# Third hop of a graph kernel: gathers by pointers into the stored list sums, and list groups staged earlier

## The diff under test

`c2_rows`, its 50 zero fills and the 44 scatters into it are gone. While the list is gathered, VectorE computes for every first-hop row a pointer: the place in `c2_list_rows` at which that row's segment ends, or ABSENT (`find_pointers`, 40 pieces, one per dense slot; four small matmul groups help). One store writes them to `pointers`. In stage B GpSimd gathers one 4-byte pointer per listed edge (`point`) where it scattered a tile; stage C gathers its rows from `c2_list_rows` by these, rows without a pointer being skipped and their weight set to zero (`w3`). The list's first two groups are staged right behind the totals, and the group past the last, which was gathered and never read, is no longer staged.

The diff, cut to its core:

```diff
     assert all(kept_window(d)[1] <= (D_OFFS[d - 1] if d > 0 else D_UNIT - FOUR) - STEP for d in range(KEPT_STEPS))
-    ZERO_FILLS = TILES // G
...
     c1_dram = nc.dram_tensor("c1_rows", (REAL * P, D), f32).ap()
-    c2_dram = nc.dram_tensor("c2_rows", (CROWS, D), f32).ap()
     c2_list_dram = nc.dram_tensor("c2_list_rows", (CROWS, D), f32).ap()
+    pointer_dram = nc.dram_tensor("pointers", (SLOTS * P, 1), i32).ap()
     list_dram = nc.dram_tensor("listed_edges", (P * TILES, FIELDS), f32).ap()
     keys_out_dram = nc.dram_tensor("keys_out", (SLOTS * P,), f32).ap()
...
         eps = sb("eps", [P, 1])
-        zeros = sb("zeros", [P, RPP * D])
...
         gather_idx = [sb(f"gather_idx{k}", [P, Q], i32) for k in range(3)]
-        scatter_idx = [sb(f"scatter_idx{k}", [P, Q], i32) for k in range(2)]
+        scatter_idx = sb("scatter_idx", [P, G], i32)
+        pointers = [sb(f"pointers{k}", [P, Q], i32) for k in range(2)]
+        c2_row = sb("c2_row", [P, SLOTS], i32)
+        w3 = sb("w3", [P, SLOTS])
...
                 load_ahead(dense, 1)
                 if a > 0:
                     store_u(a - 1, 1)
-                zero_c2(a)
 
             each_a_step(step_a)
...
             for l in range(1, LIST_ALL):
                 if l == 2:
 
...
-                    for k in range(3):
-                        if zeroed < ZERO_FILLS:
-                            zero_c2(zeroed)
-                            zeroed += 1
-            assert zeroed == ZERO_FILLS
             store_behind(list_step(LIST_ALL - 1), 0)
+            sp.wait_ge(pointers_ready, 1)
+            sp.dma_start(pointer_dram.rearrange("(h p c) o -> p h (c o)", h=2, c=P), src_i[:, :, :]).then_inc(pointers_stored, 16)
 
...
+            sp.wait_ge(keys2_loaded, 16 * (n_groups - FIRST_GROUPS + B_STEPS + 1))
             load_keys2(0, G, 0, C_TILE)
...
-            for g in range(FIRST_GROUPS + 1):
+            for g in range(FIRST_GROUPS):
                 list_group(g, g % 4)
             n_groups = group_count(pool)
             with pool.Fori(FIRST_GROUPS, n_groups) as g:
-                list_group(g + 1, FIRST_GROUPS % 4)
+                list_group(g, FIRST_GROUPS % 4)
...
-            def scatter_c2(q, k, staged, copied):
-                if staged is not None:
-                    pool.wait_ge(scatter_staged, staged)
-                    limit(CROWS)
-                pool.wait_ge(sum_copied, copied)
-                limit(CROWS)
-                scatter(c2_dram[:, :], sums[:, q, :], scatter_idx[k][:, q:q + 1], c2_scattered[q // 2])
+            def point(q, k):
+                gather(pointers[k][:, q:q + 1], pointer_dram, gather_idx[k][:, q:q + 1], pointers_in[q // 2])
 
             for half in range(2):
                 pool.wait_ge(halves_stored[half], 16 * A_STEPS)
-                limit(CROWS)
-            pool.wait_ge(rows_ready, 16 * (ZERO_FILLS + Q))
-            limit(CROWS)
+                limit(REAL * P)
+            pool.wait_ge(rows_ready, 16 * Q)
+            limit(REAL * P)
             for q in range(Q):
                 gather_b(q, 0, A_STEPS + 1 if q == 0 else None, TILES, c1_dram)
+            pool.wait_ge(pointers_stored, 16 * 15)
+            limit(REAL * P)
             for b in range(B_STEPS):
                 e = TILES + Q * b
                 for q in range(Q):
                     if b + 1 < B_STEPS or q < G:
                         gather_b(q, (b + 1) % 2, A_STEPS + b + 2 if q == 0 else None, e + q + 1, c1_dram)
-                    scatter_c2(q, b % 2, b + 1 if q == 0 else None, e + q + 1)
+                    point(q, b % 2)
             with pool.Fori(FIRST_GROUPS, n_groups) as g:
                 e = TILES + G * g
+                pool.wait_ge(gather_staged, A_STEPS + B_STEPS + 1 + G * (g - FIRST_GROUPS))
+                limit(REAL * P)
+                for q in range(G):
+                    point(q, B_STEPS % 2)
                 for q in range(G):
                     gather_b(q, B_STEPS % 2, A_STEPS + B_STEPS + 1 + G * (g - FIRST_GROUPS) + q + 1, e + q + 1, c1_dram)
-                    scatter_c2(q, B_STEPS % 2, B_STEPS + G * (g - FIRST_GROUPS) + q + 1, e + q + 1)
 
 
             C_TILE = TILES + G * n_groups
             C_STAGED = A_STEPS + B_STEPS + 1 + G * (n_groups - FIRST_GROUPS)
-            for q in range(G):
-                pool.wait_ge(c2_scattered[q], 32 * B_STEPS + (32 * (n_groups - FIRST_GROUPS) if q < 2 else 0))
+            for half in range(2):
+                pool.wait_ge(u_stored[half], 16 * A_STEPS)
                 limit(CROWS)
             for half in range(2):
-                pool.wait_ge(u_stored[half], 16 * A_STEPS)
+                pool.wait_ge(halves_stored[half], 16 * (A_STEPS + B_STEPS) + (16 * (n_groups - FIRST_GROUPS) if half == 0 else 0))
                 limit(CROWS)
 
             def gather_c(n, k):
@@ -975,14 +967,14 @@
                 limit(CROWS)
                 pool.wait_ge(summed, C_TILE + n - G + 1)
                 limit(CROWS)
...
+                gather(rows_in[k][:, :].bitcast(i32), c2_list_dram.bitcast(i32), gather_idx[2][:, k:k + 1], gathered[k])
...
 
-            def copy_sum(e, bank, k, stores=None, scatters=None):
+            def copy_sum(e, bank, k, stores=None):
                 act.wait_ge(summed, e + 1)
                 if stores is not None:
                     until(act, halves_stored[k // G], stores)
-                if scatters is not None and k % 2 == 0:
-                    until(act, c2_scattered[k // 2], scatters)
                 act.copy(sums[:, k, :], ps_sum[bank][:, 0:D]).then_inc(sum_copied, 1)
 
...
                         pe.wait_ge(listed_copied, A_STEPS)
+                        pe.wait_ge(sum_copied, TILES)
                         pe.matmul(ps_u[0][:, 0:SLOTS], ones[:, :], active[:, :], start=True, stop=True)
+                        for h in range(2):
+                            pe.matmul(ps_sum[0][:, h * P:(h + 1) * P], active[:, h * P:(h + 1) * P], below[:, :], start=True, stop=True)
+                            pe.matmul(ps_sum[0][:, SLOTS + h * P:SLOTS + (h + 1) * P], active[:, h * P:(h + 1) * P], upto_tile[:, 0, 0:P],
+                                      start=True, stop=True)
                         for h in range(2):
                             last = pe.matmul(ps_list[:, SLOTS + h:SLOTS + h + 1], active[:, h * P:(h + 1) * P], ones[:, 0:1],
                                              start=True, stop=True)
@@ -1540,8 +1532,17 @@
                     if l == LIST0 - 1 and q == 1:
                         pe.wait_ge(totalled, 1)
                         for h in range(2):
-                            last = pe.matmul(ps_u[1][:, 0:SLOTS], totals_bc[:, h, :], upto_tile[:, h, :],
-                                             start=h == 0, stop=h == 1)
+                            pe.matmul(ps_u[1][:, 0:SLOTS], totals_bc[:, h, :], upto_tile[:, h, :],
+                                      start=h == 0, stop=h == 1)
+                        for k in range(2):
+                            for h in range(2):
+                                last = pe.matmul(ps_sum[1][:, SLOTS + k:SLOTS + k + 1], upto_tile[:, h, k * P:(k + 1) * P], totals[:, h:h + 1],
+                                                 start=h == 0, stop=h == 1)
+                        last.then_inc(totals_ready, 1)
+                    if l == LIST0 + 2 and q == 0:
+                        pe.wait_ge(totalled, 2)
+                        for h in range(2):
+                            last = pe.matmul(ps_sum[1][:, h * P:(h + 1) * P], totals_bc[:, h, :], ident[:, :], start=True, stop=True)
                         last.then_inc(totals_ready, 1)
             pe.wait_ge(listed_ready, 1)
             turn_lists([[t[:, h * P:(h + 1) * P] for h in range(2)] for t in (key_in2, own2_f)], listed_turned)
...
                 dve.tensor_tensor(w2[:, cols], part[:, :, 2], part[:, :, 3], ALU.add).then_inc(entries_blank, 1)
                 dve.wait_ge(entries_blank, 2 * g + 1)
                 dve.tensor_tensor(w2[:, cols], w2[:, cols], part[:, :, 4], ALU.add).then_inc(entries_blank, 1)
+
+            begun = (sums[:, 0:2, :], sums[:, 2:4, :])
+            tiles_begun = [sums[:, 4 + 2 * k:6 + 2 * k, :].rearrange("p k d -> p (k d)") for k in range(2)]
+
+            def find_pointers(n):
+
+                if n == 0:
+                    for half in range(2):
+                        dve.wait_ge(halves_stored[half], 16 * A_STEPS)
+                    after(dve.tensor_tensor(edges_before[:, :], ps_sum[1][:, SLOTS:SLOTS + 2], totals[:, :], ALU.subtract), list_chain, chain_done)
+                if n in (1, 2):
+                    h = n - 1
+                    after(dve.tensor_scalar(next_f[:, h, :], ps_sum[0][:, h * P:(h + 1) * P], edges_before[:, h:h + 1], None, ALU.add), list_chain, chain_done)
+                if n == 3:
+                    dve.memset(sums[:, :, :], 0.0)
+                    dve.memset(src_f[:, :, 0:1], 0.0)
```

(148 more changed lines are left out.)

12 lines of the change are left out of this document (2 added, 10 removed).

## The program it belongs to

```python
def spmm(src, dst, w, feats):                    # 25,000 edges, dst sorted, 100,000 nodes
    return segment_sum(w[:, None] * feats[src], dst, num_segments=100000)
c1 = spmm(src, dst, w, x)                        # x: 100000 x 256 float32
c2 = spmm(src, dst, w, c1)
c3 = spmm(src, dst, w, c2)
y  = concat([x, c1, c2, c3], axis=1) @ shared_weight + output_bias
out = layernorm(x + y)                           # per row, eps 1e-5
```

## Where the time went without the edit

| | before |
|---|---|
| median of 3 runs (lowest, highest) | 1566.71 us (1564.68, 1567.03) |
| the profiled execution: time, span | 1569.08 us, 1567.2 us |
| granted TensorE clock, mean | 0.973 |
| busy: PE, DVE, ACT, POOL | 91%, 76%, 69%, 68% |
| moved by DMA | 446.53 MB, mean 285 GB/s |
| HBM read, written | 227.02 MB, 225.94 MB |

### Its profile

How to read it: one execution, slowest core, us unless ns; L and a number is a source line. 1 busy time by engine, 2 the same in 40 slices (tenths; PEclk the granted TensorE clock), 3 DMA queues, 4 the chain that set the end, 5 groups by cost and what they waited for, 6 DMA issues and landing times. The chain is left out here.

```text
span 1567.2 us, 31229 instructions
## 1 busy us (share of the span) xinstructions
PE 1427.1 (91%) x7970; PEld 1197.4 (76%) x7970; DVE 1193.6 (76%) x4909; ACT 1077.1 (69%) x2674; POOL 1072.7 (68%) x1047
## 2 busy tenths in 40 slices
PE   7999999999999977599989999998889888899993
PEld 5888888888888855378878877777767776677882
DVE  6877777777777767678754434699999999999873
ACT  4777777777777743368865444577877878788774
POOL 4577777777777753767746666357777777777764
PEclk9999999999999988799999999999999999999996
DMA  8889899988899989579987777799999999999862
GB/s 258 280 289 294 291 312 308 302 297 291 302 305 300 306 289 340 172 271 359 370 296 193 177 178 176 222 302 330 326 333 330 330 326 329 333 338 329 299 223 92
DMA packets 222087, 446.53 MB, mean 285 GB/s; under 512 B 30749, under 2 KB 136424, under 8 KB 221914
## 3 DMA queue, kind: packets, MB, share of 16 engines
q1 hardware_dynamic: 171462, 337.11, 62.4%
q0 software_dynamic: 49456, 106.72, 23.3%
q10 hardware_dynamic: 996, 0.72, 0.2%
HBM read 227.02 MB, written 225.94 MB: 289 GB/s over the span
## 5 line engine op out<-in xcount | busy, mean ns | idle before, releaser
L1392 PE MATMUL ps_y<-w_sb,xT 128*128 128x256 f32 x2640 | 700.9, 391 | 29.9 <-DVE y_ring L1716 16.8
L1392 PEld LDWEIGHTS ps_y<-w_sb,xT 128*128 128x128 f32 x2640 | 474.2, 194 | 98.0 <-ACT xT L1104 28.3
L1117 ACT ACTIVATE o_ring<-y_ring,shift,rstd 128x256 f32<-128x256 f32 (+1 forms) x782 | 422.2, 589 | 0.0
L1716 DVE TENSOR_TENSOR y_ring<-ps_y,bias 128x512 f32<-128x512 f32 x391 | 268.6, 687 | 137.8 <-PE ps_y L1392 122.4
L1722 DVE BATCH_NORM_STATS2 stats<-y_ring 128x6 f32<-128x256 f32 (+1 forms) x782 | 290.9, 413 | 3.7
L857 POOL DMA_INDIRECT rows_in<-in_x,gather_idx x200 | 201.1, 1006 | 87.4 <-issue 63.8
L857 POOL DMA_INDIRECT tails_found<-tail_keys,table_idx x200 | 200.3, 1001 | 81.5 <-issue 58.5
L861 POOL DMA_INDIRECT out_rows<-u_out,tailo_idx x197 | 202.4, 1027 | 74.2 <-issue 47.8
L857 POOL DMA_INDIRECT rows_in<-out_rows,tailx_idx x160 | 167.0, 1044 | 83.9 <-DVE sums L2399 36.7
L1476 PE MATMUL ps_u<-w_sb,cT 128*128 128x256 f32 x788 | 206.2, 384 | 0.0
L1381 PE MATMUL ps_xT<-ident,x_ring 128*128 128x128 f32 x1196 | 185.5, 279 | 14.3 <-ACT xT L1104 7.5
(11 more groups left out here) (283 smaller groups left out, 2236.8 us busy)
## 6 DMA issues: line engine op xcount, KB each, us to landing
x_ring<-in_x SPq DMA_DIRECT2D x195, 512.0 KB
out_rows<-o_ring SPq DMA_DIRECT2D x195, 512.0 KB
c_rows<-zeros SPq DMA_DIRECT2D x50, 512.0 KB
c_rows<-sums SPq DMA_DIRECT2D x49, 512.0 KB
u_rows<-u_out SPq DMA_DIRECT2D x49, 512.0 KB, 6.0
keys_bc<-u_rows SPq DMA_DIRECT2D x25, 512.0 KB, 7.2
tails_found<-u_rows SPq DMA_DIRECT2D x12, 512.0 KB, 7.6
listed<-u_rows SPq DMA_DIRECT2D x12, 512.0 KB, 6.1
```

Source lines behind the costliest of these rows:

```text
L1117: last = act.activation(o_ring[slot][0:rows, r * D:(r + 1) * D], y_ring[k][0:rows, r * D:(r + 1) * D], ACT.Identity, bias=shift[k][0:rows, ...
L1392: last = pe.matmul(ps_y[p % 2][0:rows, r * D:(r + 1) * D], columns_of(p)[0][:, q * P:q * P + rows], w_sb[:, c, :], start=c == 0, stop=c == ...
L1716: dve.tensor_tensor(y_ring[k][0:rows, half * 2 * D:(half + 1) * 2 * D], ps_y[half][0:rows, :], bias2[0:rows, :], ALU.add).then_inc(y_copie ...
```

## On the chip

The kernel now needs 1.3% more time.

| | before | after |
|---|---|---|
| median (lowest, highest) | 1567.04 us (1564.68, 1569.89), 6 runs | 1587.32 us (1585.77, 1588.29), 6 runs |
| span of the profiled execution | 1567.2 us | 1589.5 us |
| moved by DMA | 446.53 MB | 410.75 MB |
| busy: PE, DVE, ACT, POOL | 91%, 76%, 69%, 68% | 90%, 76%, 68%, 67% |

The ratio is 1.0127 with a 95% interval of [1.0114, 1.0140]: 1.27% slower, where 0.8% faster was forecast.

What follows compares the result with a forecast made beforehand. It took neither TensorE nor the DMA queues to limit the list stage throughout, GpSimd's issue to pace stage B and TensorE's order stage C. Sum: -9 - 1 + 1 - 2 - 2 = -13 us; predicted 1553.5 us, range 1542 to 1564 us.

Steps and rivals of the forecast that it cites:

- its pace of 2.65 us a tile stays: B stage: pointer gathers replace scatters, GpSimd issues either in about 1.0 us, so its pace stays; no term in the sum.
- The strongest way to the other side: List stage: 16 us of pointer work delays VectorE, only some 8 us come back from fills: about 1575 us; slower, chance 0.07.
- the pointer arithmetic: List stage: some 40 VectorE operations, 16 us in all, mostly filling waits behind 57 us of GpSimd issue; 1 us charged.
- The list stage's start: First list gather about 9 us earlier, from 50 zero fills removed and two groups staged directly behind the totals.
- the fills end at about 587 us: List stage: up to about 587 us zero fills keep the DMA share at 0.95 while TensorE is half idle.
- The list's group past the last: Between list and B stage's first gather: its removal saves only 1 us, as the keys' store and load run beside it.
- Hand-over to stage C: Before the first third-hop gather: 4.99 us remain partly, pointer gathers no longer alternate with the last group; 2 us saved.
- Stage C: Third-hop stage: absent rows are skipped, but TensorE's order sets the pace; 2 us saved.

## Afterwards

### Why the prediction was wrong

The forecast was 1553.5 us, 13 us faster; measured were 1587.3 us, 20 us slower than 1567.0 us. The main cause is one wait in program order. The changed kernel lets VectorE take the pointers of a step of stage B (the second hop) at the head of the next step, ahead of staging the next row gathers' indices. In the first of the stops the last of these pointer gathers was issued 1 us after VectorE came to the wait, and landed 6.3 us after its issue began (706.02 to 712.29; the median of all pointer gathers is 4.6 us). GpSimd issues all gathers in order and stopped for the indices four times, 26.3 us together; the B stage, between two gathers that both kernels have, went from 92.95 to 119.14 us. With the pointers taken four slots later and none of the work left out (called the repaired kernel from here on), the kernel took 1563.0 us beside 1568.7 us before, and the B stage 92.05 us. With only such a wait put into the kernel before (VectorE waits for a step's scatters one step sooner) it took 1601.8 us, with stops of 31.6 us together. So the place of the wait is the cause, shown in both directions.

Point by point:

- **The step that failed: "its pace of 2.65 us a tile stays" in stage B.** The prediction put this stage at nothing; it measured 26.2 us more. It compared issue times, a scatter and a pointer gather at 1.0 us each, and that was right: between two gathers without a stop the kernel after has 2.60 us a tile. It didn't ask who waits for the new transfer. A scatter's landing was awaited one whole step later, 21 us by the pace of 2.65 us; a pointer gather's landing was awaited at once, by the engine that feeds the gathers. The Trainium skill, "DMA: Bandwidth & Descriptors", section "Anatomy of one DMA — SWDGE (gpsimd) path", puts the fixed cost of a GpSimd-issued transfer at about 2.0 us, most of it the confirmation that the last byte landed. The trace differs: 3.2 to 6.2 us from issue to landing for 128 elements of 4 bytes, so here the measurement decides. That a wait lasts until the landing, as that page of the Trainium skill says, is what the trace has too: VectorE went on at 712.29, 5.3 us after the issue had ended.
- **The strongest way to the other side was named wrongly.** It was the pointer arithmetic, estimated at 16 us of VectorE work in the list stage, at 1575 us. The arithmetic is about 11.1 us (57.16 us busy between 600 and 660 us, 46.05 us without most of it). With two stand-in operations in its place the repaired kernel took 1559.1 us instead of 1563.0 us, with intervals that just overlap, and the first second-hop gather came 2.6 us earlier; 2.0 us of that were left at the first third-hop gather, and no run places the rest of the 4 us. The forecast charged 1 us, as if it would hide behind 57 us of GpSimd issue; but VectorE was then 57.2 us busy of those 60 and finished the list after GpSimd: it wrote the next gathers' indices at 664.91, GpSimd had begun its last list gather at 658.33.
- **The list stage's start was put 9 us earlier; it came 5.7 us earlier** (601.59 against 607.33), and most of that is not shown to be the change's, and that the two traces lie this far apart is in part luck. A second execution with the code of the kernel before up to the B stage (the one with only the wait moved) had its first list gather at 603.24, 4.1 us earlier than the first. What all traces agree on is smaller. From VectorE's copy of the list's ends to the first list gather it is 6.98 us in both executions with the old staging and 3.65 us with the two groups staged directly behind the totals: 3.3 us gained. Ahead of that copy some 1.5 us are lost, as VectorE now waits for TensorE's added matmuls (0.72 us before the totals, 1.62 us instead of 0.84 us before the ends). The rest goes with the time at which the look-ups land. With all 50 zero fills put back into the repaired kernel the first list gather moved from 601.22 to 602.71 and the whole time from 1563.0 to 1564.0 us, with overlapping intervals; what the fills are worth is open between nothing and a few microseconds. Nor did the fills end at about 587 us, as the prediction had it: three more are issued from 592.10 us.
- **The list's group past the last, which is no longer staged: 1 us forecast.** From the last list gather that carries data to the first second-hop gather it was 9.43 us before and 7.65 us after, 1.8 us less. GpSimd stood idle 6.66 us of these 7.65 us: VectorE wrote the indices only at 665.26.
- **Half of this lead was lost again.** The first second-hop gather came 6.8 us earlier (666.33 against 673.16), the ninth only 3.7 us, as GpSimd waited 9.48 us instead of 6.51 us for the first sums.
- **Hand-over to stage C: 2 us forecast, 0.5 us seen.** In the group that runs in the loop the pointers are again taken ahead of the indices, a stop of 4.84 us. Ahead of the first third-hop gather GpSimd stood 4.42 us instead of 4.99 us; by the program it now waits there for the stored sums instead of the scatters, the profile names no releaser.
- **Stage C: 2 us forecast, none seen.** From the first third-hop gather to the end it is 757.1 us before and 757.4 us after, though absent rows are no longer fetched. The repaired kernel with and without the fills, whose code is the same there, differs by 2.4 us in this stretch (755.1 and 757.6), so 2 us could not be told from single traces.

What the change gives without the wait is then the repaired kernel's 0.41% (0.27% to 0.55%): 5.7 us by the medians, 4 to 9 us by the interval, against 13 us forecast. In which stage these microseconds are won is open.

### What to carry to other kernels

When one transfer replaces another at the same issue cost, list for both who waits for the landing, how long after the issue, and what that engine would have staged next. A take-up of results placed ahead of the staging for the next step turned a landing of 6 us into a stop of 5.6 to 6.9 us, once per step, in which the other engines ran dry too; a third buffer and semaphores by parity let it move behind. The 36 MB less traffic was worth little: the fills, 26 MB of it, cost 1 us by the medians when they were put back, within the intervals. And before a shift of a few microseconds at an inner event is put down to a change, the same event is worth reading in a second execution of unchanged code: here two of them differed by 4.1 us.

### What the runs showed of the hardware

A gather of 128 elements of 4 bytes is no cheaper to issue than one of 128 rows of 1 KB (0.99 to 1.06 us of GpSimd for the one, mostly 1.00 to 1.03 us for the other), and in the kernel after it took 3.2 to 6.2 us, median 4.6 us, from issue to landing, while 512 KB stores from the sync queue beside it took a median of 3.1 us. Fifty stores of 512 KB, which lift the DMA share of a window from 0.68 to 0.95, cost the kernel 1 us by the medians, within their intervals, and 1.5 us at the first list gather behind them, less than two executions of the same code differ there.

In the stop shown above TensorE's granted clock fell too. In the kernel after TensorE was busy 0.88 us between 710 and 715 us; between 715 and 720 us it was busy all the time, at a granted clock of 0.50, the level of 1.2 GHz, and 15 of its instructions ran, where in the repaired kernel, which had not stopped, 28 ran at 1.00. The kernel after first, then the repaired kernel (time, TensorE, its weight loads, VectorE, ScalarE, GpSimd, clock, DMA share, GB/s):

```profile
710.00:715.00 5.00, 0.88 (x2) 0.82 (x3) 2.29 (x11) 0.00 (x0) 0.99 (x1) 0.85 0.64 215
715.00:720.00 5.00, 5.00 (x15) 3.96 (x15) 4.48 (x21) 4.28 (x11) 3.49 (x4) 0.50 0.28 83
```

```profile
715.00:720.00 5.00, 5.00 (x28) 4.41 (x28) 4.78 (x21) 4.00 (x12) 3.78 (x5) 1.00 1.04 380
```
